# Eight-core attention and feed-forward kernel: row maxima turned on VectorE in blocks of 32, four head outputs folded in one bank, second branch placed anew

**Profile.** How to read it: one execution, slowest core, us unless ns; L and a number is a source line. 1 busy time by engine, 2 the same in 40 slices (tenths; PEclk the granted TensorE clock), 3 DMA queues, 4 the chain that set the end, 5 groups by cost and what they waited for, 6 DMA issues and landing times.

```text
span 1173.8 us, 26474 instructions; the slowest of 8 cores (1167.9 to 1173.8 us)
## 1 busy us (share of the span) xinstructions
PE 1057.7 (90%) x9528; PEld 742.0 (63%) x9528; DVE 1017.1 (87%) x1597; ACT 913.0 (78%) x2051; POOL 1044.2 (89%) x864
## 2 busy tenths in 40 slices
PE   4787817599999999999999999999999999999997
PEld 3443402376677677677777776666677677777785
DVE  5999852689999999999999999899899989999992
ACT  3597847568878978888888887887878978888863
POOL 4598977989999999999999999999999999999931
PEclk9888858889999999999999999999999999999998
DMA  8454572100111111111012114111011111101002
GB/s 214 130 144 105 159 201 74 47 11 29 36 38 36 30 40 33 34 30 45 26 45 85 40 56 117 30 31 40 31 38 36 36 35 34 32 24 41 2 2 73
DMA packets 88759, 67.15 MB, mean 57 GB/s; under 512 B 54366, under 2 KB 77364, under 8 KB 88628
## 3 DMA queue, kind: packets, MB, share of 16 engines
q1 hardware_dynamic: 88628, 65.45, 20.1%
HBM read 45.89 MB, written 19.53 MB: 56 GB/s over the span
## 4 chain that ended last, share of the span: by engine, by line
PE 60%; POOL 12%; ACT 10%; DVE 10%; issue 7%; DMA 1%; SPq 0%; ACTq 0%; DVEq 0%; POOLq 0%
PE rotating_ps L984 17%; PE out_ps L1002 8%; PE rotating_ps L988 7%; PE rotating_ps L969 7%; PE second_ps L1544 5%; PE second_ps L1674 4%; ACT weights_T L1063 4%; PE second_ps L1633 3%; PE second_ps L1717 2%; PE second_ps L1651 2%; DVE inverse_ps L1109 2%; POOL values L331 2%; ACT weights L1047 1%; DVE weights L1135 1%; PE second_ps L1622 1%
## 5 line engine op out<-in xcount | busy, mean ns | idle before, releaser
L1063 ACT ACTIVATE weights_T<-rotating_ps 128x512 f32<-128x512 f32 x512 | 318.1, 623 | 82.2 <-PE rotating_ps L988 79.0
L1047 ACT ACTIVATE weights<-rotating_ps 128x512 f32<-128x512 f32 x512 | 315.9, 623 | 53.7 <-PE rotating_ps L969 53.4
L984 PE MATMUL rotating_ps<-ident,weights 128*128 128x128 f32 x2048 | 322.5, 280 | 11.7 <-ACT weights_T L1063 9.4
L1219 POOL TENSOR_TENSOR pair<-weights 128x1024 f32<-128x1024 f32 x128 | 302.9, 2367 | 0.9 <-issue 0.9
L984 PEld LDWEIGHTS rotating_ps<-ident,weights 128*128 128x128 f32 x2048 | 239.3, 143 | 96.3 <-ACT weights_T L1063 35.7
L1135 DVE CUSTOM_DVE_ANT_1 weights<-weights,inverse_ps,row_top 128x1024 f32<-128x1024 f32 x192 | 244.9, 1276 | 14.0
L1109 DVE RECIPROCAL inverse_ps<-oct 128x256 f32<-128x256 f32 x128 | 224.7, 1755 | 34.5 <-POOL oct L1231 34.5
L969 PE MATMUL rotating_ps<-k_stack,q_stack 128*128 128x512 bf16 x512 | 195.4, 385 | 4.6 <-ACT weights L1047 3.0
L1209 POOL TENSOR_SCALAR weights<-weights 128x1536 f32<-128x1536 f32 x128 | 188.8, 1475 | 10.8
L988 PE MATMUL rotating_ps<-top_row,minus_ones 128*128 128x512 bf16 x512 | 194.8, 380 | 0.0
L1125 DVE TENSOR_TENSOR inverse_ps<-inverse_ps,pair 128x512 f32<-128x512 f32 x256 | 172.3, 693 | 2.2
(11 more groups left out here) (224 smaller groups left out, 1692.0 us busy)
## 6 DMA issues: line engine op xcount, KB each, us to landing
k_stack<-scratch_kstack SPq DMA_DIRECT2D x128, 96.0 KB, 2.3
scratch_values<-values SPq DMA_DIRECT2D x16, 512.0 KB, 3.4
head_values<-scratch_values SPq DMA_DIRECT2D x16, 512.0 KB, 3.6
scratch_kstack<-part SPq DMA_DIRECT2D x48, 128.0 KB
x_tiles<-in_x SPq DMA_DIRECT2D x8, 512.0 KB, 9.7
k_stack<-scratch_kstack SPq DMA_DIRECT2D x64, 64.0 KB, 2.3
f_wqkv<-in_wqkv SPq DMA_DIRECT2D x4, 768.0 KB, 7.9
f_w<-in_w SPq DMA_DIRECT2D x4, 682.0 KB
```

The source lines that it names most:

```text
L984: pe.matmul(out[:, j * P:(j + 1) * P], score_piece(t, 8 * n + g)[:, j * P:(j + 1) * P], const["ident"][:, :], start=(j == 0), stop=False, ...
L1047: act.activation(score_piece(t, 8 * n + j), bank(("S", 8 * n + j))[:, :], ACT.Square).then_inc(s["emptied"], 1)
L1063: act.activation(pt[m % NPT][:, :], bank(("T", m))[:, :], ACT.Exp).then_inc(s["emptied"], 1)
L1219: pool.tensor_tensor(p2[k % NPROD][:, :], d[:, 0:Q2], d[:, Q2:HALF], ALU.mult).then_inc(s["pairs"], 1)
```

**Timings so far.**

| what | value |
|---|---|
| median of 3 runs | 1177.74 us (1175.32 to 1194.61) |
| profiled execution, its own time | 1175.48 us |
| span of the slowest core in it | 1173.8 us (all cores 1167.9 to 1173.8) |
| busy PE | 1057.7 us, 90% |
| busy DVE | 1017.1 us, 87% |
| busy ACT | 913.0 us, 78% |
| busy POOL | 1044.2 us, 89% |
| mean granted clock of TensorE per core | 0.961 to 0.968 |
| chain of waits, by engine | PE 60%, POOL 12%, ACT 10%, DVE 10%, issue 7% |

**Computes.**

```python
q = yat_dense(xn, wq, bq, aq)      # (1, 4096, 16 heads, 16)
k = yat_dense(xn, wk, bk, ak)
v = yat_dense(xn, wv, bv, av)
attn = einsum('bqhd,bkhd->bhqk', q, k)
sq = attn * attn
nsum = (sum(q*q) + sum(k*k)) per query and key head
w = sq / (nsum - 2.0 * sq + EPS)
w = softmax(w, axis=-1)
out = einsum('bhqk,bkhd->bqhd', w, v) @ wo + bo
x = x + out + ffn_branch(xn)       # 2 layers, window 128, width 256
```

**Change tried.** Three things are changed.

- The two bf16 parts of the row maxima are written by DVE four times, each 32 rows' values in the column pair of their own block of 32 (the other blocks get zeros by a mask of ones and zeros). DVE then turns the 128 x 128 tile in blocks of 32 into the row tile, so that the values stand in rows 0 and 1, 32 and 33, and so on; the matrix of -1 is now full. The matmul with the identity, its bank use and ACT's copy are gone.
- The folded outputs of the four tiles of a head go to one bank, 17 columns each, in four matmuls in a row, and ACT keeps them with one copy. The taken-out outputs have a ring of five tiles instead of two.
- The lists of places of the second branch are new on every engine. There are fewer calls between which to place: 112 fewer on PE and on ACT, 64 more on DVE.

```diff
@@ -794,7 +794,7 @@
 NOCT = 3
 
 SCORES = 20
-ROW, TURN, WEIGH = 11, 12, 14
+TURN, WEIGH = 12, 14
 TAKE_OUT, FOLD, SETTLED = 22, 23, 6
 STEPS = 8 * N + FOLD + SETTLED - 7
 
@@ -814,14 +814,19 @@
     return divmod(m, 8) if 0 <= m < 8 * N else None
 
 
+def folds(st):
+
+    n = (st - FOLD) // 8
+    return n // NT if piece(st - FOLD) and (st - FOLD) % 8 == 0 and n % NT == NT - 1 else None
+
+
 def slot_table():
 
     order = [("S", m) for m in range(SCORES)]
     for st in range(STEPS):
-        order += [("M", (st - ROW) // 8)] if piece(st - ROW) and (st - ROW) % 8 == 0 else []
         order += [("T", st - TURN)] if piece(st - TURN) else []
         order += [("S", st + SCORES)] if piece(st + SCORES) else []
-        order += [("F", (st - FOLD) // 8)] if piece(st - FOLD) and (st - FOLD) % 8 == 0 else []
+        order += [("F", folds(st))] if folds(st) is not None else []
     return {use: q for q, use in enumerate(order)}
 
 
@@ -834,7 +839,8 @@
         return ctx.enter_context(nc.sbuf_tensor(name, shape, dt))
 
     return {"mp": [sb(f"top_parts{i}", [P, P], BF16) for i in range(2)], "minus": sb("minus_ones", [P, P], BF16),
-            "ident16": sb("identity_bf16", [P, P], BF16), "fold": sb("fold", [P, VW])}
+            "ident16": sb("identity_bf16", [P, P], BF16), "fold": sb("fold", [P, VW]),
+            "block": sb("block_of_32", [P, P // VW])}
 
 
 def set_attend_constants(pool, const, t, s):
@@ -842,13 +848,19 @@
     fold = t["fold"]
     for parts in t["mp"]:
         pool.memset(parts[:, :], 0.0)
-    pool.memset(t["minus"][:, :], 0.0).then_inc(s["consts_set"], 1)
-    pool.wait_ge(s["consts_set"], 1)
-    pool.memset(t["minus"][0:2, :], -1.0).then_inc(s["consts_set"], 1)
+    pool.memset(t["minus"][:, :], -1.0).then_inc(s["consts_set"], 1)
+    block = t["block"][:, :]
+    pool.memset(block, 1.0).then_inc(s["blocks_set"], 1)
+    pool.wait_ge(s["blocks_set"], 1)
+    pool.affine_select(out=block, in_=block, compare_op=ALU.is_ge, fill=0.0, base=0,
+                       pattern=[[-VW, P // VW]], channel_multiplier=1).then_inc(s["blocks_set"], 1)
+    pool.wait_ge(s["blocks_set"], 2)
+    pool.affine_select(out=block, in_=block, compare_op=ALU.is_ge, fill=0.0, base=VW - 1,
+                       pattern=[[VW, P // VW]], channel_multiplier=-1).then_inc(s["blocks_set"], 1)
     pool.tensor_copy(t["ident16"][:, :], const["ident"][:, :]).then_inc(s["consts_set"], 1)
     pool.memset(fold[:, :], 0.0).then_inc(s["consts_set"], 1)
     for j in range(P // VW):
-        pool.wait_ge(s["consts_set"], j + 4)
+        pool.wait_ge(s["consts_set"], j + 3)
         pool.affine_select(out=fold[:, :], in_=fold[:, :], compare_op=ALU.not_equal, fill=1.0, base=-j * VW,
                            pattern=[[-1, VW]], channel_multiplier=1).then_inc(s["consts_set"], 1)
 
@@ -871,13 +883,13 @@
             "pt": [sb(f"weights_T{i}", [P, G]) for i in range(NPT)],
             "top": sb("row_top", [P, 4, 4]),
             "mrow": [sb(f"top_row{i}", [P, P], BF16) for i in range(2)],
-            "oT": [sb(f"out_T{i}", [P, P]) for i in range(2)],
+            "oT": sb("out_T", [P, NT + 1, P]),
             "rsum": sb("row_sum_inv", [P, NT, H]),
             "rot": [bank(f"rotating{i}") for i in range(NROT)],
             "ops": bank("out"), "inv": [bank(f"inverse{i}") for i in range(2)]}
 
 
-ATTEND_SEMS = """k_loaded0 k_loaded1 v_loaded q_loaded0 q_loaded1 q_loaded2 q_loaded3 consts_set
+ATTEND_SEMS = """blocks_set top_rows k_loaded0 k_loaded1 v_loaded q_loaded0 q_loaded1 q_loaded2 q_loaded3 consts_set
     filled weighed emptied out_taken
     oct_inv quad_inv pair_inv top top_high top_parts sums_inv normalised denoms last_denoms pairs quads octs"""
 
@@ -969,22 +981,18 @@
         pe.matmul(out[:, :], qst[n % 4][:, :], kst[:, j * G:(j + 1) * G],
                   start=True, stop=True).then_inc(s["filled"], 1)
 
-    def row_of_tops(n):
-
-        out = bank(("M", n))
-        if n == 0:
-            pe.wait_ge(s["consts_set"], 4 + P // VW)
-        pe.wait_ge(s["top_parts"], n + 1)
-        pe.matmul(out[:, 0:P], t["mp"][n % 2][:, :], t["ident16"][:, :], start=True, stop=True).then_inc(s["filled"], 1)
-
     def turn(n, g):
 
         out = bank(("T", 8 * n + g))
+        if g == 0:
+            pe.wait_ge(s["top"], 4 * n + 4)
         for j in range(4):
             pe.matmul(out[:, j * P:(j + 1) * P], score_piece(t, 8 * n + g)[:, j * P:(j + 1) * P], const["ident"][:, :],
                       start=(j == 0), stop=False, is_transpose=True, skip_group_check=True)
+        if n == 0 and g == 0:
+            pe.wait_ge(s["consts_set"], 3 + P // VW)
         if g == 0:
-            pe.wait_ge(s["emptied"], SLOT["M", n] + 1)
+            pe.wait_ge(s["top_rows"], n + 1)
         pe.matmul(out[:, :].rearrange("p (j q) -> p j q", j=4), t["minus"][:, :],
                   t["mrow"][n % 2][:, :].unsqueeze(1).broadcast_to([P, 4, P]),
                   start=False, stop=True, skip_group_check=True).then_inc(s["filled"], 1)
@@ -1003,18 +1011,17 @@
                            pt[m % NPT][:, j * P:(j + 1) * P], start=(g == 0), stop=(g == 7), skip_group_check=True)
         mm.then_inc(s["weighed"], 1)
 
-    def fold_out(n):
-
-        out = bank(("F", n))
-        pe.wait_ge(s["out_taken"], n + 1)
-        pe.matmul(out[:, 0:DH + 1], oT[n % 2][:, :], t["fold"][:, 0:DH + 1],
-                  start=True, stop=True).then_inc(s["filled"], 1)
+    def fold_out(h):
+
+        out = bank(("F", h))
+        pe.wait_ge(s["out_taken"], NT * (h + 1))
+        for i in range(NT):
+            mm = pe.matmul(out[:, i * (DH + 1):(i + 1) * (DH + 1)], oT[:, (h * NT + i) % (NT + 1), :], t["fold"][:, 0:DH + 1],
+                           start=True, stop=True)
+        mm.then_inc(s["filled"], 1)
 
     next(side)
     for st in range(-SCORES, STEPS):
-        if piece(st - ROW) and (st - ROW) % 8 == 0:
-            row_of_tops((st - ROW) // 8)
-            next(side)
         if piece(st - TURN):
             turn(*piece(st - TURN))
             next(side)
@@ -1025,8 +1032,8 @@
             for m in range(st - WEIGH - TOGETHER + 1, st - WEIGH + 1):
                 weigh(*piece(m))
                 next(side)
-        if piece(st - FOLD) and (st - FOLD) % 8 == 0:
-            fold_out((st - FOLD) // 8)
+        if folds(st) is not None:
+            fold_out(folds(st))
             next(side)
     for _ in ffn:
         pass
@@ -1051,9 +1058,6 @@
         d = score_piece(t, m)
         act.wait_ge(s["emptied"], SLOT["S", m] + 1)
         act.activation(d, d, ACT.Copy, bias=POLE * SHRINK, scale=-1.5 * SHRINK).then_inc(s["last_denoms"], 1)
-
-    def copy_row(n):
-        act.activation(t["mrow"][n % 2][:, :], bank(("M", n))[:, 0:P], ACT.Copy).then_inc(s["emptied"], 1)
 
     def exponentials(n, g):
 
@@ -1064,18 +1068,17 @@
 
     def take_out(n):
         act.wait_ge(s["weighed"], 8 * n + 8)
-        act.activation(oT[n % 2][:, :], ops[:, 0:P], ACT.Copy).then_inc(s["out_taken"], 1)
-
-    def keep_out(n):
-        h, tile = divmod(n, NT)
-        act.activation(keep["heads"][:, tile, h, :], bank(("F", n))[:, 0:DH + 1], ACT.Copy).then_inc(s["emptied"], 1)
-
-    act.wait_ge(s["consts_set"], 4 + P // VW)
+        if n > NT:
+            act.wait_ge(s["filled"], SLOT["F", (n - NT - 1) // NT] + 1)
+        act.activation(oT[:, n % (NT + 1), :], ops[:, 0:P], ACT.Copy).then_inc(s["out_taken"], 1)
+
+    def keep_out(h):
+        act.activation(keep["heads"][:, :, h, :], bank(("F", h))[:, 0:NT * (DH + 1)].rearrange("p (t d) -> p t d", t=NT),
+                       ACT.Copy).then_inc(s["emptied"], 1)
+
+    act.wait_ge(s["consts_set"], 3 + P // VW)
     next(side)
     for st in range(-SCORES, STEPS):
-        if piece(st - ROW) and (st - ROW) % 8 == 0:
-            copy_row((st - ROW) // 8)
-            next(side)
         if piece(st - TURN):
             exponentials(*piece(st - TURN))
             next(side)
@@ -1088,8 +1091,8 @@
         if piece(st + SCORES - 1) and (st + SCORES) % 4 == 0:
             denominators(st + SCORES - 1)
             next(side)
-        if piece(st - FOLD) and (st - FOLD) % 8 == 0:
-            keep_out((st - FOLD) // 8)
+        if folds(st) is not None:
+            keep_out(folds(st))
             next(side)
     for _ in ffn:
         pass
@@ -1100,6 +1103,9 @@
     next(side)
 
     p2, p4, p8, inv, top = t["p2"], t["p4"], t["p8"], t["inv"], t["top"]
+
+    def parts_of(n):
+        return t["mp"][n % 2][:, :].rearrange("p (j c) -> p j c", c=VW)
 
     def invert(k):
 
@@ -1138,25 +1144,33 @@
 
     def split_high(n):
 
-        mp, high = t["mp"][n % 2], top[:, n % 4, 3:4]
         dve.wait_ge(s["top"], 4 * n + 4)
         if n == 0:
             dve.wait_ge(s["consts_set"], 1)
+            dve.wait_ge(s["blocks_set"], 3)
         if n >= 2:
-            dve.wait_ge(s["filled"], SLOT["M", n - 2] + 1)
-        dve.tensor_copy(mp[:, 0:1], high).then_inc(s["top_high"], 1)
+            dve.wait_ge(s["top_rows"], n - 1)
```

(40 more changed lines are left out.)

**Outcome.** Run time went up by 4.3%.

The changed kernel is slower: 1228.2 us median of 4 runs (1224.92 to 1289.07). The ratio to the kernel before is 1.043, with a 95% interval of 1.0375 to 1.0485. (Each kernel had runs in which one half of the chip was disturbed; the ratio leaves them out.) In the profiled execution the slowest core's span went from 1173.8 to 1228.0 us.

The account below looks back on a forecast made before the run. The prediction took POOL to bound 300 to 1100 us, leaving only the start and tail to change: 1177.74 - 8 (tail) + 2 (DVE in the tail) - 2 (start) = 1169.7, say 1169 us; range 1158 to 1179 us.

Parts of the forecast that it names:

- POOL waits for nobody: From 300 to 1100 us POOL, busy 96.41 us of 100, sets the pace; lighter PE or ACT cannot shorten this stretch.
- the turn of 128x128 on DVE: On DVE, one added turn per tile, estimated at 0.25 us.
- the two wider splits: On DVE, the two instructions writing the row maximum's parts, estimated at 0.1 us more per tile together.
- DVE gets 22 us in all: Turn and wider splits add 0.35 us for each of 64 tiles, fitting in DVE's 47 us idle from 300 to 1100 us.
- about 8 us come out of the tail: After 1100 us, the new placement takes about 8 of PE's saved 14.1 us out of the tail.
- 2 us from the start: At the start of the stage, the change may win 2 us.
- 2 us are given back in the tail: After 1100 us, DVE adds about 0.35 us per tile for the five or so last tiles, near 2 us.
- the strongest way to a slower kernel: DVE sets the pace with 22 us added, plus 4 for disturbed placement: about 1204 us; slower by over 2% given 0.05.

**Why the prediction was wrong.**

The main cause: two DVE instructions per tile on 128x4 elements, which write the bf16 parts of the row maximum (the splits) through a mask in SBUF, wait until the POOL instruction then running ends (its elementwise power excepted). From 300 to 1100 us they take 0.79 and 0.90 us on the mean instead of 0.15 and 0.21 us. Over the whole execution the splits went from 22.8 to 114.0 us, 91 us more on DVE. DVE, busy 97% from 300 to 1100 us, then held up POOL by 45.3 us in these 800. Put alone into the kernel before, they made it 1.047 times as slow (1233.2 us); in the changed kernel, the mask read from PSUM instead of SBUF brought the splits to 0.235 us and the time to 1178.62 us, 1.0002 times before.

Point by point:

- That POOL waits for nobody, that the change takes no instruction from it, and that its stretch from 300 to 1100 us so gets no shorter. Right for the kernel before, and it fits that the savings brought nothing: with the four folds of a head in one bank alone, which takes 48 bank uses and 48 ACT copies away, the ratio was 1.0012 (0.9999 to 1.0025). (The saving of PE's 64 matmuls was not tested alone.) But POOL's pace was taken for one that the change could not slow down. POOL's largest group still has the same mean, 2367 and 2366 ns; its own instructions did not slow down. What changed is that DVE's results came late.
- That the turn of 128x128 on DVE takes 0.25 us. It takes 0.293 us (252 to 311 ns), whether POOL runs or not. Near enough. PE's waits for the turned row, 42.5 us in all, came for the most part with the held splits ahead of it: with the mask in PSUM they were 14.8 us in all, and 4.4 us from 300 to 1100 us against 27.7 us.
- That the two wider splits take 0.1 us more per tile, so that DVE gets 22 us in all, which fits in its idle time (put at 47 us from one window of 100 us; over the 800 us it was 800 - 744.2 = 55.8 us). This is the step that failed. The splits took 1.34 us more per tile, thirteen times the estimate. Over the span they added 91 us and the turn 19 us; as the instruction behind a split begins about 0.1 us before the split ends, in these records, DVE's busy time rose by 1110.0 - 1017.1 = 92.9 us. The estimate started from the 205 ns of the old one-column form and had no term for a wait. The new forms, with a four-column source in SBUF (and in the second two inputs in SBUF), wait for POOL; the old ones with one column did not (146 to 216 ns). The number of columns alone does not do it: with the same four columns and the mask in PSUM the two splits measured 0.235 us each, 0.11 us more than before for both. So the estimate was good for an instruction that is not held.
- That about 8 us come out of the tail and 2 us from the start, and 2 us are given back in the tail. No net gain was seen, even without the held splits. The tail, from the end of POOL's last products of the attention to the end of the execution, was 47.0 to 49.1 us on the eight cores before and 42.1 to 44.1 us with the mask in PSUM (48.4 and 44.1 us on the slowest cores). So 4 to 5 us did come out of it, against 6 net. But the rest gave them back: on the slowest cores POOL's stretch from its first instruction on the weights to its last product was 940.1 us before and 947.1 us there, and it began 2.6 us later (185.3 and 187.9 us), where 2 us were to be won. Each is one execution of its kernel. With the mask in PSUM the kernel took 1.0002 times the time before with the new places of the second branch, and 1.0063 times with the old ones: the new places were worth some 7 us, which paid for what the turn and the refreshed mask put on DVE.
- That the strongest way to a slower kernel is DVE setting the pace and POOL beginning to wait for inverted pairs, 1204 us. The way was the right one, though POOL waited mostly for second-branch statistics (40.8 us of the 45.3). The size was again that of 22 us on DVE instead of 93, and 5% was too little a chance for it: DVE had 5.9 to 7 us in 100 to spare, and two mis-sized instructions per tile were enough to use that up.

The price of such a wait could be read before: POOL is busy 96 us of 100, most of it with instructions of 0.7 to 2.4 us. An instruction of another engine that must wait for POOL would at such a share nearly always find it running, and wait for 0.4 to 1.2 us. That is an estimate from half of POOL's durations; 84 of 104 splits did wait, and these took 0.98 and 1.01 us on the mean. That the new forms would wait at all could not be read from the trace before, where from 300 to 1100 us no DVE instruction ends late in this way. By the Trainium skill, SBUF — State Buffer, section Who interferes with whom, both new forms are of the kinds that can contend with GpSimd for the port pair they share; the runs with the mask in SBUF and in PSUM agree with it, POOL's power excepted.

**What to carry to other kernels.**

Where POOL runs without a gap, look at the operands of every small DVE instruction before its size: if it waits for POOL, it costs the rest of a POOL instruction (here up to 2.4 us), not its own 0.2 us. One operand in PSUM was enough to stop the wait here, at the price of a 0.15 us copy. An engine that waits for nobody tells that a saving elsewhere is worth little, but not that a load elsewhere is harmless: ask how much slack its suppliers have, here 56 us in 800, and price the added load with its waits.

**What the runs showed of the hardware.**

- The splits were not held by every POOL instruction. Under POOL's elementwise power of 128x16 elements, 2.93 us long, both took their plain time in the kernel after:

```profile
548.56 2.93 POOL L2137 TENSOR_TENSOR f_rinv<-f_ssq,f_minus_half 128x16 f32<-128x16 f32 x1
549.23 0.23 DVE L1153 TENSOR_SCALAR top_parts<-block_of,row_top 128x4 bf16<-128x4 f32 x1
549.96 0.23 DVE L1159 SCALAR_TENSOR_TENSOR top_parts<-block_of,row_top,top_parts 128x4 bf16<-128x4 f32 x1
550.69 0.30 DVE L1167 STREAM_TRANSPOSE top_row<-top_parts 128x128 bf16<-128x128 bf16 x1
```

  On the eight cores all 24 splits under such a power ran free, while all 680 under POOL's other instructions were held; with the wide splits alone in the kernel before it was 50 free and 719 held. What holds them is thus not that POOL is busy. That it is POOL's access to SBUF, which for 16 elements may be over early, fits, but was not tested.
- With the mask of the splits in PSUM none of 759 was held, each taking 226 to 239 ns on the slowest core. Why the first split is held with its mask in SBUF, by its four columns or by something else in its form, was not separated.
- A turn of 128x128 bf16 in blocks of 32 on DVE took 252 to 311 ns under POOL's products, scalings and power, with none held. The Trainium skill, VectorE: DVE Perf Modes, section The three transpose paths, gives 311 ns for it; the mean here is 293 ns.
- TensorE's granted clock in the stretch from 300 to 1100 us was 1.00 (2.4 GHz) before and 0.98 after, where PE stood waiting for the turned row or for banks, up to 4.4 us at a time. After the longest of these waits, from 958.3 to 962.7 us, the clock granted from 963 to 967 us was 0.50 (1.2 GHz), and from 968 us on 1.00 again. Most of these falls went with the waits: with the mask in PSUM the mean was 1.00.
